# Eight transformer stages on one core: the norm's scale and shift applied to x_t instead of being folded into the weights

## The chip, the cores and the metric

The kernel runs on one core of a Trainium2 chip. The metric is the time of one execution in microseconds (us); lower is better. TensorE multiplies matrices from SBUF into its 8 banks of PSUM, ScalarE (ACT) and VectorE (DVE) read the banks and write SBUF, GpSimd (POOL) does small work in SBUF, and SyncE (SP) and ScalarE each issue DMAs on a queue of their own. Each engine works through its own program in order and waits at semaphores.

## The reference

All data is float32: 16 samples of 128 tokens with 256 features, 16 heads of 16. In shortened form:

```python
# L0: self-attention (causal and key mask), cross-attention to ctx, ReLU FFN; after each
x = layernorm(x + sublayer(x)) * g + b          # three post-norms
# L1: cross-attention, pair mask per sample      x = norm(x + attn(x, ctx)) * gamma + beta
# L2: cross-attention, scores * weights, drop    x = norm(x + attn(x, ctx)) * gamma + beta
# L3: pre-norm decoder block
x = x + cross_attn(ln1(x), ctx)
x = x + self_attn(ln2(x), causal)
x = x + gelu(ln3(x) @ w1 + b1) @ w2 + b2
```

So there are eight stages: A0 (self), A1 (ctx), F0 (FFN), A2 and A3 (ctx), A4 (ctx), A5 (self), F1 (FFN). Each stage but A0 takes as its input a normalised tensor with a scale g and a shift b per feature.

## The kernel before

**Tiling.** One sample is 128 tokens by 256 features. Six samples are in flight: the buffers of sample x (x_hat, x_sum, x_t, k_eo, v_one and so on) are those of set x mod 6, so sample x takes the buffers of sample x - 6. All weights stay in SBUF once loaded.

**One stage of one sample.** xT: TensorE transposes x_hat (two 128x128 transposes, L702) into a bank; x_t: ScalarE copies it to SBUF, feature-major (L941). An attention stage goes on with K, Q and V (L716, L709), the scores S, the row maxima on VectorE (`max`, L1088, four per sample), `high_low`, which splits the maxima into two bf16 parts, their transpose mT (L875) and m_t, the transposed scores ST, the subtraction `shift`, `exp` on ScalarE, the products PV, and oT, o_norm, nT, o_t, O. An FFN stage has H, h_t and Y instead. Then `sum`, `square`, `stats`, `root` (GpSimd), `x_hat`, and `res`, the residual for the next stage.

**Order.** Such a step is a *beat*. The order of the beats is written out by hand, one table of digits for each engine: the n-th digit names the sample whose next beat comes n-th. TENSOR holds 1607 beats, VECTOR 1239, SCALAR 1136. Each engine runs its table in order and waits for what a beat needs. PLACES gives the bank of each beat of TensorE, EXP_PLACES and OUT_PLACES the buffer of exps_t and o_raw. `sync_lane` orders SP's loads and stores in the same way; before the table starts, SP issues the first loads in the order of its program (L582 to L596).

**The folds.** `x_hat` is normalised, without scale and shift. They are folded into the weights behind them: at seven places of TensorE's order a beat `fold` multiplies a weight matrix by the shift, one column at a time (`shift_products`, L829; L833 for the values of A5), and VectorE's beat `folded` adds the result to the bias and multiplies the matrix by the scale (`fold_norm`, L1059). The folds are of A1, F0, A2, A3, A4, A5 and F1, each once for all samples. A float32 matmul shows as two in the trace, so F0's fold of 8 columns shows as 32, and A1's as 8.

**Masks.** `pair_masks` (L1067) makes the mask of A2 for one sample from two loads of int32 (eight DMAs of 64 KB into `pair_raw`, which is one buffer). SP waits until VectorE has made the mask before the next load (L611). The mask of A5 (`sxs_rows`, L1183) is made during F0's fold; SP waits for it before the first `load_weight` (L595), since both use one buffer.

Of the kernel before, what the change touches and what calls it, by code (L numbers as in the profile page):

```python
# [9 lines left out]
ALU = mybir.AluOpType  # L10
# [4 lines left out]
B, N, D, H = 16, 128, 256, 16  # L15
# [76 lines left out]
for _s in STAGES:  # L92
# [9 lines left out]
FOLDED = {"A1": ("Q",), "A2": ("Q",), "A3": ("Q",), "A4": ("Q",), "A5": ("Q", "K", "V"), "F0": ("H",), "F1": ("H",)}  # L102
FOLD_IN = {"A0": ("A1",), "A1": ("F0", "A2"), "F0": (), "A2": ("A3",), "A3": ("A4",), "A4": ("A5",), "A5": ("F1",),
           "F1": ()}

def tensor_lane(x):
    for s in STAGES:
        if x == 0:  # L110
            yield from (("fold", t) for t in FOLD_IN[s])
        yield "xT", s
        if s in FFN:
            yield from (("H", s, 0), ("H", s, 1), ("Y", s, 0), ("Y", s, 1))
            continue
        if ATTN[s]["kv"] == "self":
            yield "K", s
        yield "Q", s
        yield "S", s
        if ATTN[s]["kv"] == "self":  # L120
            yield "V", s
        yield "mT", s
        yield "ST", s
        yield "shift", s
        if ATTN[s]["feeds"]:
            yield "K", ATTN[s]["feeds"]
        yield from (("PV", s, j) for j in range(GROUPS))
        if ATTN[s]["feeds"]:
            yield "V", ATTN[s]["feeds"]
        yield from (("oT", s), ("nT", s), ("O", s))  # L130


def vector_lane(x):
    for s in STAGES:
        if x == 0:
            yield from (("folded", t) for t in FOLD_IN[s])
        if s == "F0":
            yield "pairs", "in"
        if s in ATTN:
            if ATTN[s]["kv"] == "self":  # L140
                if ATTN[s]["b"]:
                    yield "k_eo", s
            if ATTN[s]["b"] and ATTN[s]["kv"] == "self":
                yield "v", s
# [6 lines left out]
            if ATTN[s]["feeds"] and ATTN[ATTN[s]["feeds"]]["b"]:  # L151
                yield "k_eo", ATTN[s]["feeds"]
            if ATTN[s]["feeds"] and ATTN[ATTN[s]["feeds"]]["b"]:
                yield "v", ATTN[s]["feeds"]
# [7 lines left out]
def scalar_lane(x):  # L162
    for s in STAGES:
        yield "x_t", s
        if s in FFN:
            yield from (("h_t", s, 0), ("h_t", s, 1))
            yield from (("square", n) for n in LNS_AFTER[s] if n in SQUARED)
            continue
        if ATTN[s]["kv"] == "self" and not ATTN[s]["b"]:
            yield "k_eo", s  # L170
        yield "q_t", s
        if ATTN[s]["kv"] == "self" and not ATTN[s]["b"]:
            yield "v", s
        yield "m_t", s
        yield from (("exp", s, j) for j in range(GROUPS))
        feeds = ATTN[s]["feeds"]
        if feeds and not ATTN[feeds]["b"]:
            yield "k_eo", feeds
        yield "o_raw", s
        if feeds and not ATTN[feeds]["b"]:  # L180
            yield "v", feeds
        yield "o_t", s
# [3 lines left out]
def pool_lane(x):  # L186
    for s in STAGES:
        for n in LNS_AFTER[s]:
            yield "root", n
            if x == 0 and n in POST_NORM and residual_bias(FED_BY[n]):  # L190
                yield "join", n
# [4 lines left out]
def sync_lane(x):  # L196
    yield from (("load_x", "in"), ("load_ctx", "in"), ("load_pairs", "in"), ("load_weight", "in"), ("store", "out"))
# [4 lines left out]
12435112212124110021100430022203111122220001100003403041212050201010210345204142411101444411554215415541521555000400  # L202
05033001405303333131113453253520143030314010333300333314440330134444140135100001111000011432222222323240304202222003
02145215234302422222512251225544055553545054523002330000105353333433252553011035041102353011111044441544414412222452
22042255240534002121555500001550333333051333520242053050303211411411441444001344152202322243124141225555553511525005
20005033125401014011313313453052243053044031243132214244223450642166243216615645125556664666566643636172357763337764
75325427775327777677535737666642786666448878786638444488867884388786877838777767768678768673768886878888578878583974
99879698989998999968997949567666696677968695867977776775475679996999595586997498795449899988988866898896868666966865
879564a6aa999aa9999979aaaa7aaaaaa977a9a7777897a9a675a7675aaaa585aaaa6aa8a85babb8bba88889aabbbabbbbbbbab969ba997a8ba6
6b78ba866669999abaabbbabababab7ba869b69b6ba977a79babbbaba677776ab6b8798b9776b6bbbbbaabbbbaabaaa8baaa987b67ba6b69a788  # L210
6666888787a86a8686a77b78b8b86abbbbb7777899bb86b99997b69767aba896cbcc88ccaaa8888a7ccccaccc8cbcc87c8c7a9acbbc79b7da9dd
cdd9accccdadddcdcdcdcbdbbb9ddccd9dcb8caadb8dc989cccca9b8998edeecb99ededddeceeededededeceeddebed9cccdececccceadaccdee
eeceaeaaaeeeedededc9be9edeeedc9abeceab9d9edbaddde9cdddddd9feffeeffcdccfcdfffcfcfcfcefeeedffeefdfeccdbfbfceacfaafebbb
bfffedaffffffcdfcfddbafcffffceddddccddfcccfcbdfcdbcfffffeeeeefffeeeffeefcfedbecfdfbfcecebebccbeefefefffefefdfeffcecf
ecfedcccddcdddefcdfedfedcdcfffeffffdeddfcdccdfccdddfeddeeddfedfeeedfdefefdeddfffddfffffefefeefeffff
"""
VECTOR = """
11112122220000001333343404441211000002212111100000155555224122210444001110000135353315414541443333300030111141330000
04313300114222202224040403220233311552222525150000402000000225004443355333502252551011311111433114414141505533001030
00222221222224212525445515112100140420402533333332333233131110152523235505040424424244342442434340303413000040105155  # L220
51555545253545415343343542221115111525055505004434442222225555353313111402434333433666662224666165777775444445453666
76563737376288887866777746867668887777778868868688877557858558359999696666977779749896848486699999767676777988889986
66669669699665666899988688899969697757747577675776797aaaa7a69696a79a9a9a887888788aaaa8a88788a8776aa6766765aaaa8bbbbb
9999999999999baaabb9b8aaaaa8bbbbbab77b7a7869b87986bab8bb869a9a6a99b9bb6aaaaa7aababbbaba7a6a7a6666b67bba88b88b8ab99a9
799bbbbababbababbab77867778768baab86aaa68bbb8888887bbb9bb7776ccccca8bbbcbb8cc8c98a9a9a79cccdcdcddadcdcc99d9d9cdcb9cc
9aaaaaacbccbb8dddddeeeeedccceddcbce9eeddcddeeeeecceeeeededcecd9c99eeeabbbbbbdddddeeeeaedcacccddc9ccacccccecfffffcddd
feeffccfdddddddededffffefdcddcdcfccffffdffbacccccfefeeefedeedeeeffffcfededebdfdbdbeffeecfcfcfeeeeeffcffffffeeefefefc
fcfcccbcfdddffeddfefefeffcedfffffdcdcdceedefeeeddddddcfffdfdeddfffffefdeeffffef
"""
SCALAR = """  # L230
12345112212140210014131102222031220000001031420152011020432514444411011425415555251540000450333310453031311435322225
01303014130333303444043140111135000010322332402402220321405213432422225121555504545423000025330335532523150340111153
50310444441212224522454055542010001250333335031250250530231141114444314120222321442155555325200005033331524011411031
50534030434442132222415621466421616555524666666563646733377362767532527777775737536766664876448847488348878886388678
77787638676877668788887868789749987998899999969959476666968777987869765575654799996957894974999888896899866668685896
5aaa69999a97aaaaaaaa977a779a79a9a6576a5aaaa87a5a8b88abb8ba8ababbbbbbbba69ba999a9b766b676a869baaaabbbbb86ab6b97a77b77
9abbab6a7b68b9897b7bbbbabaaabaab87b6ba66669a7888868a8a6867b87777bb8bba6b79999b69b677b8acaaaccb98888cac87ccccccc8c7c8
a79cabc9bdbabbddd9cccdccaddddddcdbdcd8cdb8dc98cc99c99baeeecb9deddedcdeeeeeeededecccedccecdaaaaedeeceeaeeded9ceb9deee
dc9ecea99dbdedddadfffeeeefcdfccccdffffffedfcfdfefbbbfcbaeafcebaffffefdcfcfddddfffcfdcccfcfbcdfcdffffebeeeefefcfedbfe
dcfbecebefeeeffffefecfecccfdecddddcfedfdcedfcfffffddcccfddddfdeedfeeeedfdeddfdffffefefefefff  # L240
# [1029 lines left out]
```

## Time and profile before

| | |
|---|---|
| three runs | 1143.73, 1144.33 (median), 1145.36 us |
| profiled execution | span 1145.2 us from the first to the last instruction; the profile gives no other time of its own |
| busy | TensorE 1111.5, VectorE 685.4, ScalarE 625.0, GpSimd 210.3 us |
| DMA | 51.40 MB, 45 GB/s in the mean; 297 and 244 GB/s in the first two of 40 slices |

A row of a group of instructions has the line, the engine, the operation, out<-in with shapes, the count, then the busy time and the mean of one in ns, then the idle time of the engine before them and what ended it. In a timeline the first number is the start and the second the length, both in us; consecutive equal instructions are merged, and brackets hold the idle time before. PE is TensorE's matmuls, PEld its weight loads, SPq SP's DMA issues.

### The profile page before, as it was taken

Reading aid. Unit: us, or ns where it says so; the run is one execution under the profiler, and the core shown is the slowest. Engines: PE = TensorE matmul, PEld = TensorE weight load, DVE = VectorE, ACT = ScalarE, POOL = GpSimd, SP = SyncE. Lnnn points to the kernel's source line nnn. Section 1 sums busy time; section 2 is a strip of 40 time slices with the busy share of each in tenths; the row PEclk is TensorE's granted clock in tenths of the full one; section 3 lists DMA queues with packets and bytes.
Section 4 is the critical chain, followed back from the end, with each engine's and each line's share of the span. In section 5 each row is a group of like instructions: output and inputs, shape, how many; then the busy total and the mean of one; then the engine's idle time right before and its main releaser. Section 6 shows DMA issues by size and latency. Waiting matters only on the chain.

```text
span 1145.2 us, 38130 instructions
## 1 busy us (share of the span) xinstructions
PE 1111.5 (97%) x15540; PEld 939.9 (82%) x15540; DVE 685.4 (60%) x1919; ACT 625.0 (55%) x1586; POOL 210.3 (18%) x319
## 2 busy tenths in 40 slices
PE   8899999999999999999999999999999999999998
PEld 6788888887878888888888888778888888877787
DVE  3364657689886445444667747864545556777651
ACT  3546544435446665645555655456655555655554
POOL 0021323121221011211222113111111221211200
PEclk9989999999999999999999999999999999999999
DMA  8610001111112000100111210111010001110000
GB/s 297 244 47 24 17 9 47 51 48 48 54 41 76 16 16 16 36 8 21 30 53 57 71 48 1 48 45 48 7 30 7 21 29 53 52 48 7 3 7 15
DMA packets 35914, 51.40 MB, mean 45 GB/s; under 512 B 5024, under 2 KB 29728, under 8 KB 32800
## 3 DMA queue, kind: packets, MB, share of 16 engines
q1 hardware_dynamic: 34208, 47.12, 12.1%
q8 instruction: 128, 2.10, 0.8%
q10 hardware_dynamic: 1536, 1.84, 0.5%
q14 instruction: 42, 0.34, 0.1%
HBM read 46.84 MB, written 2.10 MB: 43 GB/s over the span
## 4 chain that ended last, share of the span: by engine, by line
PE 80%; DVE 8%; issue 7%; POOL 2%; ACT 2%; DMA 1%; SPq 0%; ACTq 0%; POOLq 0%; DVEq 0%
PE bank L716 23%; PE bank L709 21%; PE bank L816 8%; PE bank L702 7%; PE bank L753 6%; PE bank L793 6%; PE bank L769 2%; DVE neg_max L1088 2%; PE bank L780 2%; PE bank L804 2%; POOL root L653 1%; PE bank L829 1%; PE bank L742 1%; DVE weight L1208 1%; DVE weight L1202 1%
## 5 line engine op out<-in xcount | busy, mean ns | idle before, releaser
L1088 DVE TENSOR_REDUCE neg_max<-bank 128x4 f32<-128x512 f32 x320 | 202.4, 683 | 66.2 <-PE bank L753 66.1
L653 POOL TENSOR_TENSOR root<-var_eps,halves 128x1 f32<-128x1 f32 x128 | 75.5, 591 | 754.8 <-DVE var_eps L1143 715.9
L982 ACT ACTIVATE exps_t<-bank 128x512 f32<-128x512 f32 x256 | 136.3, 605 | 27.4 <-PE bank L804 26.9
L716 PE MATMUL bank<-x_t,weights_A 128*128 128x128 f32 x1024 | 139.3, 286 | 1.6 <-ACT x_t L941 1.3
L716 PEld LDWEIGHTS bank<-x_t,weights_A 128*128 128x128 f32 x1024 | 128.1, 199 | 9.4 <-ACT x_t L941 2.8
L716 PE MATMUL bank<-x_t,weights_F 128*128 128x128 f32 x1024 | 124.7, 277 | 0.3
L716 PEld LDWEIGHTS bank<-x_t,weights_F 128*128 128x128 f32 x1024 | 119.5, 192 | 5.1 <-DVE neg_max L1088 2.2
L709 PE MATMUL bank<-weights_F,exps_t 128*128 128x256 f32 x512 | 121.1, 382 | 0.0
L816 PE MATMUL bank<-exps_t,v_one 128*32 128x128 f32 x3072 | 109.4, 278 | 4.0 <-issue 2.7
L753 PE MATMUL bank<-k_eo,q_t 32*128 32x256 f32 x1536 | 105.3, 389 | 0.3 <-issue 0.3
L709 PEld LDWEIGHTS bank<-weights_F,exps_t 128*128 128x128 f32 x512 | 93.4, 190 | 12.7 <-issue 1.2
L709 PE MATMUL bank<-weights_A,q_t 128*128 128x256 f32 x384 | 99.7, 388 | 3.2 <-ACT q_t L991 3.1
L816 PEld LDWEIGHTS bank<-exps_t,v_one 128*32 128x32 f32 x3072 | 77.5, 110 | 28.1 <-issue 14.1
L1001 ACT ACTIVATE exps_t<-bank,weights_F 128x128 f32<-128x128 f32 x256 | 73.3, 371 | 45.6 <-PE bank L716 45.4
L963 ACT ACTIVATE x_hat<-x_sum,neg_mean 128x256 f32<-128x256 f32 x112 | 57.4, 513 | 69.1 <-DVE neg_mean L1133 68.1
L793 PE MATMUL bank<-q_t,k_eo 32*128 32x128 f32 x2560 | 91.3, 279 | 0.0
L941 ACT COPY x_t<-bank 128x256 f32<-128x256 f32 x128 | 46.8, 375 | 75.5 <-PE bank L702 75.1
L979 ACT ACTIVATE exps_t<-bank,key_cols 128x512 f32<-128x512 f32 x128 | 79.0, 689 | 15.3 <-PE bank L804 14.9
L1076 DVE SCALAR_TENSOR_TENSOR k_eo<-bank,parity,k_bias_A 128x256 f32<-128x256 f32 x128 | 55.9, 479 | 48.8 <-PE bank L716 43.5
L987 ACT COPY o_raw<-bank 128x512 f32<-128x512 f32 x96 | 55.8, 588 | 52.5 <-PE bank L816 44.2
L793 PEld LDWEIGHTS bank<-q_t,k_eo 32*128 32x128 f32 x2560 | 79.2, 186 | 5.6 <-issue 3.8
L709 PEld LDWEIGHTS bank<-weights_A,q_t 128*128 128x128 f32 x384 | 67.4, 191 | 13.4 <-ACT q_t L991 4.3
(113 smaller groups left out, 1730.7 us busy)
## 6 DMA issues: line engine op xcount, KB each, us to landing
weight<-in_fside SPq DMA_DIRECT2D x16, 1024.0 KB, 4.9
weights_A<-in_weights_A SPq DMA_DIRECT2D x4, 1028.0 KB, 10.3
weights_F<-in_weights_F SPq DMA_DIRECT2D x2, 2054.0 KB, 14.8
pair_raw<-in_ik SPq DMA_DIRECT2D x64, 64.0 KB, 2.0
pair_raw<-in_ik_t SPq DMA_DIRECT2D x64, 64.0 KB, 2.0
drop_raw<-in_drop SPq DMA_DIRECT2D x16, 256.0 KB, 5.2
out<-x_sum SPq DMA_DIRECT2D x16, 128.0 KB, 1.7
x_hat<-in_x SPq DMA_DIRECT2D x13, 128.0 KB, 2.1
```

Of the source, the lines that this page charges most:

```text
L653: nc.gpsimd.tensor_tensor(root[x][:], var_eps[x][:], halves[:, e:e + 1], ALU.pow).then_inc(done["root"], 1)
L702: mm = nc.tensor.matmul(dst[:, 128 * c:128 * c + 128], src[:, 128 * c:128 * c + 128], id32[:], start=True, stop=True, is_transpose=True)
L709: mm = nc.tensor.matmul(dst, left[:, c, :], right[:, c, :], start=(c == 0), stop=(c == total - 1))
L716: mm = nc.tensor.matmul(dst[:, 128 * f:128 * f + 128], w[:, c, 128 * f:128 * f + 128], tokens_t[:, c, :], start=(c == 0), stop=(c == KC - 1))
L753: mm = nc.tensor.matmul(score_bank(x, "S", s, j)[:, 256 * c:256 * c + 256], q_t[x][group_rows(j), c, :], k_eo[x][group_rows(j), c, :, :], ...
L793: mm = nc.tensor.matmul(score_bank(x, "ST", s, j)[:, 128 * n:128 * n + 128], k_eo[x][group_rows(j), n // 2, n % 2, :], q_t[x][group_rows(j ...
L816: mm = nc.tensor.matmul(bank((x, "PV", s, 0))[32 * n:32 * n + 32, 128 * j:128 * j + 128], v_one[x][:, VE * head(j, n):VE * head(j, n) + 2 ...
L963: nc.scalar.activation(x_hat[x][:], x_sum[x][:], ACT.Square, bias=neg_mean[x][:, 0:1], accum_out=squares[x][:]).then_inc(done["square"], 1)
L979: nc.scalar.activation(dst, score_bank(x, "ST", s, j)[:], ACT.Exp, bias=key_cols[:, x:x + 1], scale=DH ** -0.5).then_inc(done["exp"], 1)
L982: nc.scalar.activation(dst, score_bank(x, "ST", s, j)[:], ACT.Exp, scale=DH ** -0.5).then_inc(done["exp"], 1)
L1001: ins = nc.scalar.activation(hidden(x, s)[:, f, :], src[:, 128 * n:128 * n + 128], ACT.Gelu if FFN[s]["gelu"] else ACT.Relu, bias=b_1[s][: ...
L1088: nc.vector.tensor_reduce(neg_max[x][:, j, :], heads, AX_X, ALU.max, negate=True).then_inc(done["max"], 1)
```

## The change

The folds are gone: the beats `fold` and `folded`, `shift_products`, `fold_norm` and the waits on them. Instead ScalarE applies scale and shift as it takes x_t out of the bank, with two activations in place of one copy. The first input is loaded a second time, feature-major, straight into x_t, so xT and x_t of A0 are gone too; the other load of x is first needed by the first sum.

```diff
                 for x, kind, s, *part in SCALAR_ORDER:
                     if kind == "x_t":
-                        if s == "A0" and x >= SETS:
-                            act.wait_ge(done["H"], nth(x - SETS, "H", "F1", 1))
                         act.wait_ge(done["xT"], nth(x, "xT", s))
-                        nc.scalar.copy(x_t[x][:], bank((x, "xT", s))[:, 0:D].rearrange("p (c q) -> p c q", c=KC)
-                                       ).then_inc(done["x_t"], 1)
+                        act.wait_ge(stage_loaded[s], all_loaded(s))
+                        g, b = (column(s, LN[INPUT_LN[s]][k]) for k in ("g", "b"))
+                        for c in range(KC):
+                            ins = nc.scalar.activation(x_t[x][:, c, :], bank((x, "xT", s))[:, 128 * c:128 * c + 128], ACT.Identity,
+                                                       bias=b[:, c:c + 1], scale=g[:, c:c + 1])
+                        ins.then_inc(done["x_t"], 1)
...
+        def load_x_t(queue, x):
+            queue.dma_start(x_t[x][:], dram["x_t"][x:x + 1].rearrange("a (c p) n -> p (a c) n", p=128)
+                            ).then_inc(x_t_loaded[x], 16)
...
             def _(sp):
-                for x in FIRST[::2]:
-                    load_x(sp, x)
+                for x in FIRST:
+                    load_x_t(sp, x)
                 load_keys(sp)
                 load_stage(sp, "A1")
-                for x in FIRST[::2]:
-                    load_ctx(sp, x)
+                for x in FIRST:
+                    load_x(sp, x)
                 load_stage(sp, "F0")
...
+                    elif kind == "load_x_t":
+                        sp.wait_ge(done["H"], nth(x - SETS, "H", "F1", 1))
+                        load_x_t(sp, x)
...
                 act.dma_start(weights["A0"][:, 0:half], dram["weights_A0"][:, 0:half]).then_inc(first_loaded, 16)
-                for x in FIRST[1::2]:
-                    load_x(act, x)
                 act.dma_start(weights["A0"][:, half:], dram["weights_A0"][:, half:]).then_inc(stage_loaded["A0"], 16)
-                for x in FIRST[1::2]:
+                for x in FIRST:
                     load_ctx(act, x)
...
-                        if s in FOLDED:
-                            act.wait_ge(bias_folded, STAGES.index(s))
+                        if s in biased:
                             for c in range(KC):
                                 ins = nc.scalar.activation(q_t[x][:, c, :], src[:, c, :], ACT.Identity,
-                                                           bias=q_bias[s][:, c:c + 1])
+                                                           bias=b_q[s][:, c:c + 1])
...
+                def pair_masks(x):
+
+                    if x == PAIR_TURNS[0]:
                         shared_mask()
...
+                def part_biases(s):
+
+                    dve.wait_ge(stage_loaded[s], all_loaded(s))
+                    dve.wait_ge(parity_made, 4)
+                    for odd in range(2):
+                        nc.vector.tensor_scalar(k_bias[s][:, odd, :], b_k[s], parity[:, odd:odd + 1], None, ALU.mult
+                                                ).then_inc(keys_biased, 1)
```

The queries of A1, which have no bias, go back to one copy. The first `part_biases` of a stage runs ahead of its first k_eo. GpSimd adds b to the residual's bias (`join_shift`) at the first `root` of a norm instead of at sample 0's.

The tables are written anew, in lanes: one for a sample's chain, one for its K and V (k_eo and v), one for its pair mask. TensorE's table is the old one without the 7 folds and the 16 xT of A0, beat for beat. VECTOR and SCALAR keep their beats, in another order; EXP_PLACES runs round the three buffers, OUT_PLACES round the two; PLACES is new. Read off the new tables:

```
VectorE, first beats: max A0 of sample 1 (4), max and high_low of 1 and 2, pairs 1, max A0 of 0 (4), pairs 0,
                      high_low of 0, o_norm of 1, ...        (before: pairs 0 and 1 as beats 77 and 78)
TensorE around mT of sample 0 (before and after): S 0, V 0, ST 2, shift 2, K A1 2, mT 0, Q 3, PV 1, PV 2, ST 0, ...
SP: the pair loads in the order 1, 0, 2, 3, ...; the first ahead of the weights of A3, A4, A5 and F1, as before;
    then those weights, the wait for sxs_rows, load_weight 0, then the pair load of 0
```

## Rows read from the trace of the kernel before

**Rows 1.** The page: busy time of each engine, and the chain by engine.

```profile
PE 1111.5 (97%) x15540; PEld 939.9 (82%) x15540; DVE 685.4 (60%) x1919; ACT 625.0 (55%) x1586; POOL 210.3 (18%) x319
PE 80%; DVE 8%; issue 7%; POOL 2%; ACT 2%; DMA 1%; SPq 0%; ACTq 0%; POOLq 0%; DVEq 0%
```

**Rows 2.** Timeline of TensorE around the folds of F0, A2, A5 and F1.

```profile
56.95 4.16 PE L829 MATMUL bank<-weights_F 128*128 128x1 f32 x32
60.97 0.67 PE L702 MATMUL bank<-id,x_hat 128*128 128x128 f32 x2
61.43 1.71 PE L829 MATMUL bank<-weights_A 128*128 128x1 f32 x8
62.99 2.05 PE L716 MATMUL bank<-x_t,weights_A 128*128 128x128 f32 x8
...
242.42 1.84 PE L829 MATMUL bank<-weights_A 128*128 128x1 f32 x16
...
245.17 1.15 PE L753 MATMUL bank<-k_eo,q_t 32*128 32x256 f32 x16
...
250.56 0.44 PE L702 MATMUL bank<-id,x_hat 128*128 128x128 f32 x2 [2.09 <-DVE weights_A L1059]
...
297.87 3.73 PE L829 MATMUL bank<-weights_F 128*128 128x1 f32 x32
```

**Rows 3.** Busy time by stretch: bounds, length, engines, PEclk, DMA share, GB/s.

```profile
59.90:66.70 6.80, 6.80 (x31) 6.38 (x30) 4.55 (x11) 1.26 (x4) 2.76 (x4) 0.50 0.51 188
251.00:254.40 3.40, 3.40 (x36) 2.74 (x37) 2.77 (x5) 1.49 (x4) 0.00 (x0) 0.50 0.00 0
302.20:305.60 3.40, 3.40 (x19) 3.32 (x17) 3.37 (x8) 1.09 (x4) 1.31 (x2) 0.50 0.00 0
```

**Rows 4.** Groups by line and shape, four of ScalarE.

```profile
L982 ACT ACTIVATE exps_t<-bank 128x512 f32<-128x512 f32 x256 | 136.3, 605 | 27.4 <-PE bank L804 26.9
L955 ACT ACTIVATE q_t<-bank,q_bias_A 128x128 f32<-128x128 f32 x160 | 50.3, 369 | 38.6 <-PE bank L716 38.2
L941 ACT COPY x_t<-bank 128x256 f32<-128x256 f32 x128 | 46.8, 375 | 75.5 <-PE bank L702 75.1
L979 ACT ACTIVATE exps_t<-bank,key_cols 128x512 f32<-128x512 f32 x128 | 79.0, 689 | 15.3 <-PE bank L804 14.9
```

**Rows 5.** Who waited for line 941: us, times.

```profile
  PEld bank L716: 3.4, 9
```

**Rows 6.** Timeline of SP's queue at the start.

```profile
27.09 1.86 SPq L558 DMA_DIRECT2D pair_raw<-in_ik_t  x4
...
32.62 0.59 SPq L571 DMA_DIRECT2D rows_F<-in_rows_F  x1
```

**Rows 7.** DMAs issued from 32 to 33.2 us: count, KB each, us to landing.

```profile
weights_F<-in_weights_F SPq DMA_DIRECT2D x1, 2054.0 KB, 15.6
...
rows_F<-in_rows_F SPq DMA_DIRECT2D x1, 128.0 KB, 18.0
```

**Rows 8.** Busy time by stretch, while the loads fill the DMA engines.

```profile
36.00:44.00 8.00, 6.15 (x152) 5.26 (x148) 0.27 (x2) 5.05 (x12) 0.00 (x0) 1.00 1.04 428
```

**Rows 9.** Timeline of VectorE: high_low of sample 0, the second pair mask.

```profile
33.73 0.17 DVE L1102 TENSOR_TENSOR m_parts<-neg_max,m_parts 128x16 bf16<-128x16 f32 x1
...
112.12 0.69 DVE L1067 TENSOR_SCALAR pair_rows<-pair_raw 128x1024 bf16<-128x1024 int32 x1 [5.59 <-DMA pair_raw<-in_ik_t]
```

**Rows 10.** Timeline of TensorE: start, mT of sample 0, two waits, late in the kernel.

```profile
9.56 6.65 PE L716 MATMUL bank<-x_t,weights_A 128*128 128x128 f32 x32 [0.59 <-ACT x_t L941]
...
34.47 0.22 PE L875 MATMUL bank<-idb,m_parts 128*128 128x128 bf16 x1
...
39.35 0.41 PE L816 MATMUL bank<-exps_t,v_one 128*32 128x128 f32 x3 [1.85 <-issue]
...
113.59 0.41 PE L702 MATMUL bank<-id,x_t 128*128 128x128 f32 x2 [1.67 <-DVE x_t L1111]
...
1134.93 3.73 PE L716 MATMUL bank<-x_t,weights_F 128*128 128x128 f32 x32
```

More of the change, by code:

```diff
@@ L97, with chain_of_tensor @@
 WEIGHT_COLS = {s: MATRIX_COLS[s] + KC * len(COLUMNS[s]) for s in STAGES}
[L102 to L108, printed above, removed]
+def chain_of_tensor(x):
     for s in STAGES:
[L110 to L112 removed]
+        if s != "A0":
+            yield "xT", s
         if s in FFN:
@@ L159, in vector_lane, with keys_of_vector, masks_of_vector, chain_of_scalar @@
             yield "x_hat", n
-def scalar_lane(x):
+def keys_of_vector(x):
+    for s in ATTN:
+        if ATTN[s]["b"]:
+            yield from (("k_eo", s), ("v", s))
+def masks_of_vector(x):
+    yield "pairs", "in"
+def chain_of_scalar(x):
     for s in STAGES:
-        yield "x_t", s
+        if s != "A0":
+            yield "x_t", s
         if s in FFN:
             yield from (("h_t", s, 0), ("h_t", s, 1))
[L167 to L182, printed above, removed]
-        yield from (("square", n) for n in LNS_AFTER[s] if n in SQUARED)
-def pool_lane(x):
+        else:
+            yield "q_t", s
+            yield "m_t", s
+            yield from (("exp", s, j) for j in range(GROUPS))
+            yield "o_raw", s
+            yield "o_t", s
+        yield from (("square", n) for n in LNS_AFTER[s] if n in SQUARED)
+def keys_of_scalar(x):
+    for s in ATTN:
+        if not ATTN[s]["b"]:
+            yield from (("k_eo", s), ("v", s))
+def chain_of_pool(x):
     for s in STAGES:
@@ L275 @@
-310626461452734774747343343
-"""
-def in_turn(turns, lane):
-    left = [iter(list(lane(x))) for x in range(B)]
-    return [(x, *next(left[x])) for x in (int(digit, 16) for digit in "".join(turns.split()))]
-TENSOR_ORDER, VECTOR_ORDER, SCALAR_ORDER, POOL_ORDER, SYNC_ORDER = (
-    in_turn(t, lane) for t, lane in ((TENSOR, tensor_lane), (VECTOR, vector_lane), (SCALAR, scalar_lane),
-                                     (POOL, pool_lane), (SYNC, sync_lane)))
+01234567012345674051723674051362740561327406153740613572406143056174230651472306512034675121043675210437651046357123
@@ new lines, in in_turn @@
+def in_turn(turns, *lanes):
+    left = [iter(list(lane(x))) for lane in lanes for x in range(B)]
+    return [(n % B, *next(left[n])) for n in (SYMBOLS.index(symbol) for symbol in "".join(turns.split()))]
+TENSOR_ORDER = in_turn(TENSOR, chain_of_tensor, keys_of_tensor)
+VECTOR_ORDER = in_turn(VECTOR, chain_of_vector, keys_of_vector, masks_of_vector)
+SCALAR_ORDER = in_turn(SCALAR, chain_of_scalar, keys_of_scalar)
+POOL_ORDER = in_turn(POOL, chain_of_pool)
+SYNC_ORDER = in_turn(SYNC, loads_of_sync, pairs_of_sync, weight_of_sync)
@@ L294 @@
         NTH[_beat] = _seen[_beat[1]] = _seen.get(_beat[1], 0) + 1
-TAKEN_BY = {"fold": "folded", "xT": "x_t", "K": "k_eo", "Q": "q_t", "V": "v", "mT": "m_t", "oT": "o_norm", "nT": "o_t", "O": "sum",
+TAKEN_BY = {"xT": "x_t", "K": "k_eo", "Q": "q_t", "V": "v", "mT": "m_t", "oT": "o_norm", "nT": "o_t", "O": "sum",
             "Y": "sum", "H": "h_t"}
@@ L452, in program @@
         done = {k: sem(f"done_{k}") for k in ("xT", "K", "Q", "S", "V", "mT", "ST", "shift", "PV", "oT", "nT", "O",
-                                              "H", "Y", "fold")}
+                                              "H", "Y")}
         done |= {k: sem(f"done_{k}") for k in ("x_t", "square", "v_copy", "k_copy", "q_t", "m_t", "exp", "o_raw", "o_t", "h_t")}
-        done |= {k: sem(f"done_{k}") for k in ("pairs", "folded", "k_eo", "v", "times", "lower", "max", "high_low", "o_norm", "sum",
+        done |= {k: sem(f"done_{k}") for k in ("pairs", "k_eo", "v", "times", "lower", "max", "high_low", "o_norm", "sum",
                                                "stats", "x_hat")}
@@ L646, in join_shift, with first_root @@
                                             ALU.add).then_inc(shifts_joined, 1)
+                def first_root(n):
+                    return min(nth(y, "root", n) for y in range(B))
                 def var_root(x, n):
```

245 lines of the change are left out of this document (91 added, 154 removed).

## The prediction

> **What bounds the kernel now.** First the page: TensorE is busy 97% of the span and makes 80% of the chain that ended last; VectorE stands at 60%, ScalarE at 55% [rows 1]. So the time is the length of TensorE's queue, which it works through in a fixed order, plus what it waits. Work taken off that queue is gained whole, a delay of another engine counts only as far as TensorE stands still for it, and an edit to ScalarE or VectorE is to be judged by the beat of TensorE that waits next. Then TensorE in order of time around the folds: the fold of F0 (32 matmuls of one column) holds it from 56.95 to 60.97, that of A2 from 61.43 to 62.99, that of A5 from 242.42 to 245.17, that of F1 takes 3.73 us, and at 250.56 it had stood 2.09 us for VectorE scaling A5's weights [rows 2]. Next the granted clock: it is 0.50 (1.2 of 2.4 GHz) in three stretches of 6.8, 3.4 and 3.4 us, which begin during or behind the folds of F0, A5 and F1, with TensorE busy all the while [rows 3]. Last the start, queue by queue: SP's loads, their landings, and the first waits of VectorE and TensorE [rows 6 to 10].
>
> **The change, part by part.** The sum is made on the profiled execution, 1145.2 us, which is 0.9 above the median of the three runs (1144.33).
>
> *Folds on TensorE.* All go: F0 4.02, A2 1.56, A5 2.75, F1 3.73, and A3 and A4 with 8 matmuls each, half of A5's 16 in 1.84, so 0.9 each: 13.9 us [rows 2]. A1's (0.9) lies before the stall below and only lengthens it.
>
> *Transposes of the first input.* A pair at 60.97 held TensorE 0.46 us at half clock, so 0.23 at full [rows 2]. Ten of the sixteen sets come after the start: 2.3. Their x_t DMAs are no price there: 128 KB each, which SP may issue once TensorE is through with the old set's H, by the new table 12 to 43 of its beats ahead of the K that needs them.
>
> *Clock.* Of the 13.6 us at half clock, 1.07 (59.90 to 60.97) and 1.56 are the folds themselves; the other 11.0 would take 5.5 at full clock [rows 2, 3]. I take it that the stretches go with the folds: 5.5. Bounds 0 and 5.5.
>
> *Waits that go.* The 2.09 us for the scaling [rows 2], and 1.67 us at 113.59, where VectorE had stood 5.59 us for the second pair mask [rows 9, 10], which now comes elsewhere: 3.8.
>
> *x_t on ScalarE.* A copy of 128x256 takes 375 ns. In its place stand two activations of 128x128 with a bias and a scale column: 369 ns each with one column (L955), and a column costs 84 more at L979 than L982 has without [rows 4]. So 738 to 906 ns, 0.36 to 0.53 more; I take 0.45. ScalarE gains 112 x 0.45, loses the 16 copies of A0 and 16 times 0.36 at the queries of A1: 38 us more, 58% busy, no bound. But x_t is waited for: TensorE stood for it at 9 places before a Q, K or H matmul, and at 4 others, which two more rows of that view hold [rows 5]. These 13 come 0.45 later: 5.9 us. Bounds: 0 (hidden), and 112 x 0.45 = 50 (hidden nowhere).
>
> *The early pair masks: a new wait.* In the new table VectorE's queue runs: maxima and high_low of sets 1 and 2, **pairs(1)**, the four maxima of set 0, **pairs(0)**, high_low(0). SP's turns are pairs 1, 0, 2. pair_raw is a single buffer, so the load of pairs(0) can start only when VectorE has made pairs(1). More, it stands in SP's program behind the loads of A3, A4, A5, F1 and behind load_weight. Behind it wait high_low(0) on VectorE, then mT(0) on TensorE, and behind mT(0) everything, TensorE's order being kept.
>
> When does it land? Before, the first pair load was issued by 28.95 and F1's rows, last of the stage loads, at 32.62; these landed 18.0 us later, at 50.6, behind F1's 2 MB, which landed at 47.7 [rows 6, 7]. Ahead of pairs(0) there is now more: SP carries six x_t and six x instead of three x and three ctx, 768 KB more (ScalarE's queue carries as much as before), and load_weight with 1024 and 256 KB. That is 2.1 MB, at the 428 GB/s of the full stretch 4.9 us [rows 8]. Then its own 512 KB: 1.2 us at that rate, 5.59 where it was waited for alone [rows 9]; I take 2.2. It lands at 50.6 + 4.9 + 2.2 = 57.7 (56.7 to 61.1). The mask takes 0.69 and high_low two small operations of some 0.2 [rows 9], so mT(0) starts at 58.8 instead of 34.47 [rows 10]: TensorE is **24.3 us** late at this beat (23.3 to 27.7), whatever it gained at the start.
>
> It also starts again from a standstill of over 20 us. At 9.56, behind its first waits, 32 matmuls took 6.65 us, late in the kernel 3.73 [rows 10]: I add 2.9 for the clock. Given back: before, TensorE stood 1.85 us in this stretch with no releaser shown, and 1.53 at a second place, both while the loads filled the DMA engines [rows 8, 10]; after 57.7 those loads are done: 3.4.
>
> *Nothing or little.* Folds and biases on VectorE (off the path but for the 2.09), the bias split moved into the first k_eo, the waits on stage_loaded in x_t (landed long before), the join on GpSimd, x for the first sum (needed 10 us or more after the first scores): 0, hidden by TensorE's queue. New orders of VectorE and ScalarE and other buffers: 0, with 8 us either way, since all idle time of TensorE is 34 us [rows 1].
>
> *Sum.* Gone: 13.9 + 2.3 + 5.5 + 3.8 + 3.4 = 28.9. Added: 24.3 + 2.9 + 5.9 = 33.1. That is 4.2 us more, 1149.4 on the span and **1149** against the median (1144.33 + 4.2 = 1148.5, rounded up because the bounds of the stall reach further upward).
>
> **Rivals.**
>
> *1, not slower: the second pair load lands early.* One mechanism: landing time, one for one. At 53.5 us the change breaks even; if VectorE finds the masks ready there is no stall and no restart, the 3.4 us of gaps stay, A1's fold is gained: 28.9 - 3.4 + 0.9 - 5.9 = 20.5 less, 1124. For it: when SP had nothing else, the load needed 5.59 us from release to landing [rows 9], and SP's issues are cheap. Against: SP's landings followed its issue order throughout the start, F1's weights before its rows [rows 7], and 2 MB more would have to pass in no time.
> The Trainium skill ("DMA: Bandwidth & Descriptors", section "Queues, rings and completion order") speaks for this rival: completion is not first-in-first-out per issuing engine, and each DMA engine only drains its own ring in order. By that rule a small load could report ahead of a large one; the landings named just above don't show it.
>
> *2: the clock stretches stay.* They would not be due to the folds but to where the queue is thin, and return elsewhere: 5.5 us not gained, 1154. For it: TensorE is busy for the whole of each stretch [rows 3]. Against: each begins during a fold of 16 or 32 one-column matmuls or at most 6 us behind it.
> The Trainium skill ("TensorE: Matmul & The Clock Gate", Part 1) lets the clock follow how busy TensorE is; by that alone folds that keep it busy cost no clock, which is this rival. The rows have the clock fall with TensorE busy 6.80 of 6.80 us, so busy time by the profile is not the whole of it.
>
> *3: x_t late at many places.* If 40 of the 112 delay TensorE instead of 13, 12 us more, 1161. For it: two columns per activation, and a VectorE order that is new. Against: only 13 waits now.
>
> **How the numbers follow.** This kernel's runs tell about 0.2% from no change: 1142.0 to 1146.6. My forecast, stall and returned folds, has 0.55, its own range 1141 to 1158 (stall 23.3 to 27.7, orders 8 either way): 0.07 of it faster, 0.13 same, 0.35 slower. Rival 1 has 0.25, faster; rivals 2 and 3 0.10 each, slower. Faster 0.32, same 0.13, slower 0.55. The range 1130 to 1162 leaves out most of rival 1 at its full price and a little of rival 3.
>
> **What would show it.** Right: VectorE's first two pair masks idle before them for a DMA, the second ending near 58; TensorE standing over 20 us ahead of the transposed maximum of set 0, then a slow stretch; no one-column matmuls and no half clock at 251 and 302; x_t in 0.75 to 0.9 us, with some more waits on it. Wrong: the second mask made before 45, or idle time of TensorE past 70 us above 35 us, which would put the loss in the orders and not in the start.

## The result and the profile after

The changed kernel takes 1192.26 us (median of 4 runs, 1189.25 to 1196.45) beside 1144.03 us for the kernel before (1143.16 to 1145.36): 48.2 us more, a ratio of 1.042 [1.040, 1.045]. Forecast were 1149 us and a range of 1130 to 1162. The direction was right, the size far off. The profiled execution is the slowest of the four (1196.45 us).

The page of the changed kernel: the two rows that answer to [rows 1] (busy time; chain by engine), and of its picture of the span in 40 slices TensorE's busy tenths and granted clock.

```profile
PE 1103.3 (92%) x15392; PEld 927.1 (78%) x15392; DVE 674.0 (56%) x1892; ACT 657.0 (55%) x1666; POOL 211.0 (18%) x319
...
PE   7199999989889999999998999989999999999998
...
PEclk9589999989989999999999999999999999999999
...
PE 26%; issue 4%; DVE 2%; ACT 1%; POOL 1%; POOLq 0%; ACTq 0%; DVEq 0%
```

TensorE works 8.2 us less than before and stands 57.6 us more: idle time is span less busy time, 1194.6 - 1103.3 = 91.3 us, against 1145.2 - 1111.5 = 33.7. So the whole loss is standing. Past 70 us TensorE stands 58.3 us (length less its busy time), where it stood 24.7 before; after, then before, from 70 us to the end:

```profile
70.00:1194.60 1124.60, 1066.32 (x14821) 895.11 (x14816) 659.67 (x1842) 637.34 (x1624) 209.45 (x307) 0.99 0.10 31
70.00:1145.20 1075.20, 1050.46 (x14758) 887.04 (x14756) 656.63 (x1822) 595.83 (x1515) 203.89 (x300) 1.00 0.10 32
```

The second slice (30 to 60 us) holds the largest single piece.

That piece, in the timelines of TensorE, of VectorE and (last fence) the DMAs issued from 33 to 52 us with their count, KB each and us to landing:

```profile
33.77 0.62 PE L780 MATMUL bank<-idb,causal_rows 32*128 32x128 bf16 x16 [6.50 <-DVE neg_max L1056]
...
58.82 0.27 PE L858 MATMUL bank<-idb,m_parts 128*128 128x128 bf16 x1 [20.92 <-DVE m_parts L1070]
58.94 2.05 PE L720 MATMUL bank<-x_t,weights_A 128*128 128x128 f32 x8
```

```profile
30.98 0.69 DVE L1152 TENSOR_SCALAR sxs_rows<-drop_raw 128x1024 bf16<-128x1024 uint8 x1 [11.77 <-DMA drop_raw<-in_sxs_t]
32.33 0.69 DVE L1023 TENSOR_SCALAR pair_rows<-pair_raw 128x1024 bf16<-128x1024 int32 x1 [0.65 <-DMA pair_raw<-in_ik_t]
...
57.69 0.69 DVE L1023 TENSOR_SCALAR pair_rows<-pair_raw 128x1024 bf16<-128x1024 int32 x1 [22.27 <-DMA pair_raw<-in_ik_t]
...
58.50 0.17 DVE L1070 TENSOR_TENSOR m_parts<-neg_max,m_parts 128x16 bf16<-128x16 f32 x1
```

```profile
weights_F<-in_weights_F SPq DMA_DIRECT2D x1, 2054.0 KB, 15.6
...
drop_raw<-in_drop SPq DMA_DIRECT2D x1, 256.0 KB, 21.6
pair_raw<-in_ik SPq DMA_DIRECT2D x4, 64.0 KB, 17.3
pair_raw<-in_ik_t SPq DMA_DIRECT2D x4, 64.0 KB, 9.1
rows_F<-in_rows_F SPq DMA_DIRECT2D x1, 128.0 KB, 18.1
```

This is the forecast stall, link by link: mT of sample 0 starts at 58.82 (forecast 58.8; 34.47 before [rows 10]), behind VectorE's second mask, which waited 22.27 us for its load. F1's weights land after the same 15.6 us as in [rows 7], and the pair load behind them.

One link the forecast did not have. The first `pair_masks` also makes the mask of A5 (`sxs_rows`), so this one has come early too: VectorE stood 11.77 us for its load, and TensorE 6.50 us at 33.77. In this run that adds nothing to mT of sample 0, which waits for the second mask anyway.

What the forecast did not have is the rest. Who TensorE waited for (total us, times, longest), over the whole span:

```profile
PE bank L858 <- DVE m_parts L1070: 32.0, 6, 20.9
PE bank L706 <- DVE x_hat L1146: 13.1, 18, 2.0
PE bank L720 <- ACT x_t L923: 7.6, 14, 1.4
PE bank L780 <- DVE neg_max L1056: 7.2, 3, 6.5
```

m_parts stands for 11 us beside the stall, and x_hat holds TensorE up at 18 places; both come from VectorE. Set against the same beats before, mT of sample 0 is 24.4 us late; the lag of the mT beats falls to 14.3 at 322 us and then grows in steps to 49.7 at the last of them: a loss of about 35 us far from the start, in one stand of 7.17 us and many small ones.

The granted clock, in windows (bounds, length, busy time of TensorE, its weight loads, VectorE, ScalarE, GpSimd, clock, DMA share, GB/s): four of the slow stretches of after, then the times of two of the three of [rows 3].

```profile
40.40:64.30 23.90, 5.48 (x73) 4.86 (x73) 0.95 (x3) 1.96 (x5) 0.00 (x0) 0.50 0.68 235
...
262.20:269.10 6.90, 5.34 (x32) 4.54 (x33) 4.11 (x9) 1.43 (x4) 2.93 (x4) 0.51 0.01 4
327.10:337.30 10.20, 6.16 (x61) 4.93 (x65) 3.76 (x10) 0.36 (x2) 1.65 (x2) 0.50 0.08 10
596.70:600.20 3.50, 3.50 (x33) 3.27 (x29) 0.90 (x2) 0.12 (x1) 0.90 (x2) 0.51 0.13 36
251.00:254.40 3.40, 3.40 (x20) 2.99 (x19) 1.91 (x8) 0.49 (x3) 0.00 (x0) 1.00 0.01 2
302.20:305.60 3.40, 3.20 (x26) 2.65 (x23) 3.06 (x10) 0.27 (x1) 0.00 (x0) 1.00 0.01 2
```

At 251 and 302 us the clock is full; but the same beats run some 18 us later here, and other stretches are at half clock. Most lie where TensorE stands: for a DMA 3.56 us at 260 to 264, for m_parts 7.17 us up to 331.14:

```profile
331.14 0.27 PE L858 MATMUL bank<-idb,m_parts 128*128 128x128 bf16 x1 [7.17 <-DVE m_parts L1070]
```

Two do not: at 84.70 and at 596.70 TensorE is busy for the whole 3.50 us at half clock, without a fold.

### The profile page after: what moved, and what is told of

Read it like the earlier page. It is cut to its first block and busy times, and to the rows that moved or that the text cites. A ratio compares the mean times of both kernels' runs of the same rounds, so it can differ in the third digit from the quotient of the medians.

```text
span 1194.6 us, 37671 instructions
## 1 busy us (share of the span) xinstructions
PE 1103.3 (92%) x15392; PEld 927.1 (78%) x15392; DVE 674.0 (56%) x1892; ACT 657.0 (55%) x1666; POOL 211.0 (18%) x319
## 5 line engine op out<-in xcount | busy, mean ns | idle before, releaser
L827 PEld LDWEIGHTS bank<-exps_t,v_one 128*32 128x32 f32 x3072 | 78.1, 111 | 26.3 <-issue 11.7
L804 PE MATMUL bank<-q_t,k_eo 32*128 32x128 f32 x2560 | 93.7, 282 | 0.0
L1044 DVE SCALAR_TENSOR_TENSOR k_eo<-bank,parity,k_bias_A 128x256 f32<-128x256 f32 x128 | 55.9, 478 | 60.8 <-PE bank L720 55.6
L923 ACT ACTIVATE x_t<-bank,weights_A 128x128 f32<-128x128 f32 x160 | 64.7, 462 | 46.3 <-PE bank L706 46.3
L1099 DVE CUSTOM_DVE_ANT_0 x_sum<-bank,x_hat 128x256 f32<-128x256 f32 x80 | 33.8, 423 | 94.0 <-PE bank L713 93.4
```

Of the source, the lines that this page charges most:

```text
L804: mm = nc.tensor.matmul(score_bank(x, "ST", s, j)[:, 128 * n:128 * n + 128], k_eo[x][group_rows(j), n // 2, n % 2, :], q_t[x][group_rows(j ...
L827: mm = nc.tensor.matmul(bank((x, "PV", s, 0))[32 * n:32 * n + 32, 128 * j:128 * j + 128], v_one[x][:, VE * head(j, n):VE * head(j, n) + 2 ...
L923: ins = nc.scalar.activation(x_t[x][:, c, :], bank((x, "xT", s))[:, 128 * c:128 * c + 128], ACT.Identity, bias=b[:, c:c + 1], scale=g[:, c ...
```

## The experiments

Fourteen variants were timed, each beside runs of the kernel before, whose medians lie between 1143.99 and 1145.59 us; the ratios are to the runs beside. A difference between two variants that were not timed side by side is uncertain by that 1.6 us.

**Old orders.** After's code; the tables of VectorE, ScalarE, GpSimd and SP and the places of banks and buffers are those of before, with the folds and A0's xT and x_t struck out.

```diff
-VECTOR = """ 1111212222H0000G013333434044412110002121121100000h55555... (after)
+VECTOR = """ 11112122220000013333434044412110002212111100000h55555... (the order of before, written in after's lanes); SCALAR, POOL, SYNC, PLACES, EXP_PLACES, OUT_PLACES likewise
```

> The change with the orders of before: same code as the changed kernel, but the tables of VectorE, ScalarE, GpSimd and SP and the bank and buffer places are those of the kernel before, without the folds and the transposes of the first input (SP's with the x_t load behind the x load). TensorE's order is the same in all three. Theory A, the new orders of VectorE and ScalarE cost what is left beyond the start stall of 24.3: no stall at the start, and the folds are gained; 1144 - 13.9 - 0.9 - 2.3 - 5.5 - 2.1 + 5.9 = 1125 (1118 to 1132). Theory B, x_t takes 0.43 us longer and TensorE now waits for it and its followers at many places: the 24.3 and 2.9 of the start go, the rest of the loss stays; 1192 - 27 = 1165 or more. Theory C, the clock, slowed by TensorE's short waits, is most of it: between them, with half-clock stretches past 100 us.

Measured 1148.69 us (ratio 1.0034 [1.0020, 1.0049]). 43.6 of the 48.2 us go with the tables, but the code that was forecast to gain 20 in them (rival 1's sum) loses 4. That is above the range of theory A and far below theory B; it lies where theory C had it, but with only 6.8 us at half clock in the profile, less than before. TensorE's waits here:

```profile
PE bank L706 <- DVE x_hat L1146: 1.5, 4, 0.5
...
PE bank L858 <- DVE m_parts L1070: 1.0, 2, 0.7
```

Of the 18 waits on x_hat 4 are left, of the 32.0 us on m_parts 1.0.

**Late masks.** After, only VectorE's two early masks moved.

```diff
 VECTOR_ORDER, two beats of 1232 moved:
-max, high_low of 1 and 2, pairs 1, max A0 of 0 (4), pairs 0, high_low of 0, ...
+max, high_low of 1 and 2, max A0 of 0 (4), high_low of 0, ..., x_hat LN1 of 0, pairs 1, pairs 0, ...
```

> The changed kernel with one edit: VectorE's beats pairs 1 and pairs 0 stand behind x_hat of sample 0's LN1, about where they stood before, instead of beats 11 and 16. All else of the new orders stays. If the start stall is worth what the trace shows at mT of sample 0 (24.4 us late, plus 4 to 7 us of half clock behind it): 1192 - 24 - 3 = 1165 (1160 to 1170) by theory A and by theory B alike; the rest, some 20 us over before, must then show as waits past 250 us. If the stall only hides other waits of the start: 1180 or more.

Measured 1171.05 (1.0222 [1.0197, 1.0247]), 1 us above the forecast range: the early masks, with the mask of A5 that moves with them, cost 21.2 us. Left are 22.4 us above the old orders, in the same code: the price of the other new tables and places. The longest waits that the old orders don't have are for VectorE:

```profile
PE bank L706 <- DVE x_hat L1146: 12.5, 17, 1.9
PE bank L858 <- DVE m_parts L1070: 11.1, 5, 7.2
```

**Mask ahead of the weights.** After with its early masks; the second pair load moved in SP's program.

```diff
                 load_pairs(sp, PAIR_TURNS[0])
+                sp.wait_ge(done["pairs"], nth(PAIR_TURNS[0], "pairs", "in"))
+                load_pairs(sp, PAIR_TURNS[1])
                 for s in ("A3", "A4", "A5", "F1"):
                     load_stage(sp, s)
```

> After, with its early masks, but SP waits for the first mask right behind its load and issues the pair load of 0 ahead of the weights of A3, A4, A5 and F1 and of load_weight instead of behind them. Theory A (the stall is the load's place behind 2 MB of stage loads, as the forecast had it): the first mask is made at 33, the second load lands near 41, mT of sample 0 starts at 42 instead of 58.8, 1176 (1171 to 1181). Rival B (it is the load's own issue and the full DMA engines, wherever it stands): mT of 0 at 52 or later, 1186 or more.

Measured 1174.06 (1.0259 [1.0234, 1.0285]). VectorE's masks in its timeline:

```profile
32.62 0.69 DVE L1025 TENSOR_SCALAR pair_rows<-pair_raw 128x1024 bf16<-128x1024 int32 x1 [0.75 <-DMA pair_raw<-in_ik_t]
...
39.44 0.69 DVE L1025 TENSOR_SCALAR pair_rows<-pair_raw 128x1024 bf16<-128x1024 int32 x1 [3.73 <-DMA pair_raw<-in_ik_t]
```

The same load, ahead of the weights of A3, A4, A5 and F1 and of load_weight (7.8 MB) instead of behind them, is waited for 3.73 us instead of 22.27, and 18.2 us come back. The stall was the load's place in SP's program. The 6.50 us for the first mask stay (6.71 here).

**Two activations alone.** Before, folds and orders kept; x_t taken by two activations with a column of ones and one of zeros.

```diff
-nc.scalar.copy(x_t[x][:], bank((x, "xT", s))[:, 0:D].rearrange("p (c q) -> p c q", c=KC)).then_inc(done["x_t"], 1)
+for c in range(KC):
+    ins = nc.scalar.activation(x_t[x][:, c, :], bank((x, "xT", s))[:, 128 * c:128 * c + 128], ACT.Identity,
+                               bias=plain[:, 0:1], scale=plain[:, 1:2])
+ins.then_inc(done["x_t"], 1)
```

> The kernel before with one edit: x_t is taken out of the bank by two activations of 128x128 with a bias column of zeros and a scale column of ones in place of one copy; folds and orders stay. This is the price of the longer x_t by itself. By the prediction's step (13 places times 0.45): 1144 + 5.9 = 1150 (1147 to 1154). Theory B: 1165 or more. If hidden everywhere: 1144.

Measured 1161.91 (1.0141 [1.0118, 1.0165]): 17.1 us, three times the term of the sum. The group of ScalarE, then who TensorE's matmuls and its weight loads waited for:

```profile
L947 ACT ACTIVATE x_t<-bank,plain 128x128 f32<-128x128 f32 x256 | 101.8, 458 | 72.5 <-PE bank L706 68.2 <-issue 4.0
```

```profile
PE bank L720 <- ACT x_t L947: 8.1, 19, 1.9
...
PEld bank L720 <- ACT x_t L947: 19.8, 42, 2.3
```

The weight loads wait for x_t at 42 places where they had waited at 9 [rows 5]. Rival 3 had named 40.

**One copy, twice.** The same edit the other way round (one copy; scale and shift left out), in after and in the run with the old orders.

> The changed kernel with x_t taken out of the bank by one copy, as before; scale and shift of the norm are left out of the computation. Theory A (orders): 13 to 20 waits shorter by 0.43 us, 1192 - 8 = 1184 (1178 to 1190). Theory B (x_t's length): most of what is lost past the start comes back, 1192 - 25 = 1167 or less.

> The code of after in the orders of before (as the run with the old orders), and x_t taken by one copy; scale and shift of the norms are left out. Theory A (the two activations cost in the old orders what they cost on the kernel before alone, 17 us): 1148.7 - 17 = 1132 (1128 to 1135), so that the folds and the transposes of the first input give back 13 us. Theory B (they cost the 9 us that one copy gave back in the new orders): 1140 (1137 to 1143), and the folds gave back only 5. Waits on x_t before Q, K and H: back to about 4 us.

In after 1183.32 (1.0329 [1.0305, 1.0354]): 8.9 us back. In the old orders 1132.5 (0.9898 [0.9885, 0.9911]): 16.2 us back. The price of x_t depends on the tables: where TensorE stands for VectorE anyway, part of it is hidden. The second run also gives what folds and first input return without any of the added costs: 11.7 us. Its stretches at half clock, in windows:

```profile
102.50:109.30 6.80, 6.39 (x44) 4.93 (x44) 1.43 (x6) 1.35 (x4) 0.00 (x0) 0.50 0.28 80
235.70:239.10 3.40, 3.40 (x19) 3.13 (x16) 2.63 (x6) 1.00 (x3) 2.41 (x3) 0.51 0.00 0
286.90:293.70 6.80, 5.85 (x28) 5.80 (x29) 6.73 (x15) 1.38 (x5) 1.45 (x2) 0.50 0.00 0
```

17.0 us at half clock without a single fold, against 13.6 before: rival 2. This profiled execution had a mean granted clock of 0.992; the other four of the run had 0.995, which is about 11 us at half clock (an estimate: twice 0.5% of 1132 us).

**First input alone.** Before, and only the feature-major load of x with A0's transposes and copies struck out.

```diff
+load_x_t(sp, x) for the first six and behind each load_x of SYNC; K, Q and V of A0 wait for x_t_loaded
-("xT", "A0") of TENSOR, ("x_t", "A0") of SCALAR
```

> Before, and of the change only the first input: x loaded feature-major into x_t as well, the 16 transposes of A0 and their copies gone; folds, one copy per x_t and all other orders kept. Theory A (start earlier by 4 us as in after, and 10 transposes of 0.23 us later on): 1144.8 - 6 = 1138.5 (1135 to 1141). Rival B (the earlier start is lost at the next loads, only the transposes count): 1142.5 (1141 to 1145).

Measured 1140.75 (0.9967 [0.9954, 0.9980]): 3.4 us less than before, below the 6 of theory A and just above the 2.3 of the sum. It is the one variant that leaves nothing out and beats the kernel before clear of the noise.

**Halves of x_t.** In the old orders, the products of the first 128 features wait for the first activation alone.

```diff
-for f in range(count):
-    for c in range(KC): ...
+for c in range(KC):
+    pe.wait_ge(x_half if c == 0 else done["x_t"], nth(x, "x_t", s))
+    for f in range(count): ...
```

> The code of after in the orders of before (1148.7), and TensorE's Q, K and H take x_t half by half: all products of the first 128 features wait for the first activation alone, those of the second 128 for the second; nothing is left out. Theory A (x_t costs by the 0.43 us that the pair ends later, at the places where TensorE has nothing queued ahead): the first activation ends as early as the copy did, most of 17 us come back: 1135 (1131 to 1140). Rival B (x_t costs by the time that it takes in ScalarE's queue, so that q_t, exp and o_t behind it come later): 1145 or more.

Measured 1149.93 (1.0054 [1.0042, 1.0066]): nothing gained. The timelines of ScalarE and TensorE at one such place say why theory A was not tested:

```profile
970.83 0.81 ACT L930 ACTIVATE x_t<-bank,weights_A 128x128 f32<-128x128 f32 x2 [2.92 <-PE bank L707]
```

```profile
971.68 1.16 PE L723 MATMUL bank<-x_t,weights_A 128*128 128x128 f32 x8 [0.56 <-ACT x_t L930]
```

Q still starts only as the pair ends (970.83 + 0.81 = 971.64). In the old places 46 of the 112 beats behind an x_t write the very bank of its transpose, and so wait for both halves to be read; the Q of this row (sample 15, A1) is one of them, with bank 7 for both. The Trainium skill ("PSUM — Partial Sum Buffer", "Summary: rules for kernel authors") has matmuls go to another bank than the one being read; the next run does so.

**Halves and other banks.** PLACES written anew: each beat takes the bank that has been free longest; 19 such beats are left.

> The run with x_t taken half by half (1149.9 us), with other banks: there 46 of the 112 products behind an x_t had the very bank of its transpose and so waited for both activations all the same; here each beat of TensorE takes the bank that has been free longest, and 19 are left. Theory A (x_t costs by the end of the pair, at those places): 1143 (1139 to 1146). Rival B (it costs by the time it takes in ScalarE's queue): 1147 or more.

Measured 1144.43 (0.9993 [0.9975, 1.0011]), 5.5 us less. The weight loads' wait for x_t in the two runs:

```profile
PEld bank L723 <- ACT x_t L930: 13.5, 31, 1.3
```

```profile
PEld bank L723 <- ACT x_t L930: 1.4, 3, 0.7
```

Almost all of that wait is gone, but of the 16.2 us only a third. It is no clean test, since 1544 of the 1744 places differ and bring waits of their own. The rest of the price was not found; that later beats in ScalarE's queue shift is a guess. It is the whole change at no loss and no gain.

**Which table?** VectorE's, then ScalarE's table alone written after the new one, inside the old orders; and two repairs of VectorE's new table.

```diff
-VECTOR or SCALAR of the run with the old orders
+of the beats whose input is there (by that run's trace), the one that the new table has first
```

> The run with the old orders (1148.7 us), with VectorE's table alone written anew: whenever VectorE comes free it takes, of the beats whose input is there by the durations of that run's trace, the one that the new table has first. All other tables, banks and buffers stay old. Theory A (VectorE's order is most of what the new tables cost): 1168 or more (1165 to 1185), with stands for x_hat and m_parts. Rival B (ScalarE's order or the banks): 1153 or less.

> The run with the old orders (1148.7 us), with ScalarE's table alone written anew by the same rule (of the beats whose input is there, the one that the new table has first). Theory A (VectorE's order is most of it): 1155 (1149 to 1160). Rival B (ScalarE's order is most of it): 1165 or more.

> After with the late masks (1171.05 us), with VectorE's table written anew: of the beats whose input is there, the one that its new table has first, so that it does not stand for the head of its table while another beat is ready. All else as in after. Theory A (part of the cost is that VectorE stands for the wrong beat): 1161 (1157 to 1165). Rival B (it is which beats come first, which this keeps): 1168 or more.

> After with the two masks moved behind the first stage (at 106 and 113 us, where nothing waits behind them), and 52 beats of VectorE's new order that TensorE stood for moved ahead of work that was not awaited, each no further than to the time at which its input was there in the run with the late masks (1171.05). Tables of ScalarE, GpSimd, the banks and buffers stay as in after. Theory A (VectorE's order is what the new tables cost): the stands for those beats, some 20 us with the clock behind them, go: 1151 (1147 to 1157). Rival B (the cost is ScalarE's order, or the new banks, and the stands come again one beat on): 1165 or more.

Measured: VectorE's alone 1198.21 (1.0460 [1.0437, 1.0482]), 49.5 us worse; ScalarE's alone 1166.38 (1.0181 [1.0151, 1.0212]), 17.7 worse; the re-sorted new table 1165.64 (1.0179 [1.0163, 1.0194]), 5.4 better than the late masks; the 52 moved beats 1179.48 (1.0307 [1.0292, 1.0323]), 8.4 worse. By these numbers both theory A of VectorE's run and rival B of ScalarE's hold, which exclude each other: each half-exchange costs about as much as all tables together or more (22.4), so they are not terms that add up. Banks, buffers and the tables of GpSimd and SP were not exchanged alone; their share is open. TensorE's waits with VectorE's table exchanged, then with the 52 beats moved:

```profile
PE bank L780 <- DVE v_one L1161: 8.7, 5, 3.8
...
PE bank L827 <- DVE k_eo L1044: 4.5, 1, 4.5
```

```profile
PE bank L706 <- DVE x_hat L1146: 23.5, 18, 4.5
...
PE bank L858 <- DVE m_parts L1070: 2.0, 2, 1.7
```

In the first, beats come late that had been in time, or late by 1.3 us at most, under either whole table (k_eo, v). In the second the 11.1 us on m_parts became 2.0, and the 12.5 on x_hat 23.5: the stand moved to another beat. That these were pushed back by the moved ones is the likely reason. Of the two repairs of one engine's queue, one lost 8.4 us and one gained 5.4; neither gave back the 22.4.

**Refit.** The run with halves and other banks, the tables of VectorE and ScalarE refitted by the durations of the old orders' trace.

```diff
-VECTOR, SCALAR, EXP_PLACES, OUT_PLACES of the run with halves and other banks
+569 of 1232 beats of VECTOR and 447 of 1120 of SCALAR changed
```

> The run with x_t half by half and other banks (1144.4 us), with the tables of VectorE and ScalarE refitted to this code: some 570 and 450 places differ, each move one that lets TensorE stand less by the durations of the old orders' trace. TensorE's own table stays. Theory A (the loss beyond the first stage lies in how the tables fit the code, not in the change of x_t as such): 1137 (1132 to 1141), below before and below the run with the first input alone. Rival B (two activations per x_t cost too much under any table): 1143 or more.

Measured 1173.73 (1.0253 [1.0231, 1.0275]): 29 us worse. By the number it falls to rival B, but it does not test it, since the same code stands at 1144.43 under unfitted tables. Here the durations of one trace did not make a better table. The longest stand has no beat to blame: TensorE waits here 4.10 us in the first stage, with no releaser shown.

```profile
38.95 1.87 PE L808 MATMUL bank<-q_t,k_eo 32*128 32x128 f32 x27 [4.10 <-issue]
```

## Why the prediction was wrong

The steps of the sum beside what the runs gave:

| step | forecast | measured |
|---|---|---|
| first input | -2.3 | -3.4 (before to first input alone) |
| folds: TensorE's work, clock, wait for scaling | -13.9 - 5.5 - 2.1 = -21.5 | -8.3 (first input alone to old orders with one copy) |
| x_t | +5.9 | +16.2 in the old orders, 17.1 on before |
| new tables, masks apart | 0 ± 8 | +22.4 (old orders to late masks) |
| early masks: stall and clock, less 3.4 and 1.7 of waits that go | 24.3 + 2.9 - 5.1 = +22.1 | +21.2 (late masks to after) |
| together | +4.2 | +48.1 |

The measured column runs through one ladder of kernels, so that its sum must come out, and a step between runs that were not side by side is uncertain by up to 1.6 us; what is independent is 17.1 beside 16.2 and the 18.2 us that the moved load gave back.

*The stall: right.* Place, mechanism and size; the run with the load moved confirms the reason. That rival 1 failed follows from the same rows: the small pair loads landed behind the large one. But "SP's landings followed its issue order throughout the start" was misread, in the trace of before already. DMAs issued from 10 to 14 us, SP's `rows_A` at 9.85 and the four of `in_sxs` behind it:

```profile
rows_A<-in_rows_A SPq DMA_DIRECT2D x1, 512.0 KB, 18.0
drop_raw<-in_sxs SPq DMA_DIRECT2D x4, 16.0 KB, 14.2
```

The four, issued at 10.36 to 12.89, landed by 26.3, `rows_A` at 27.8. In after, the 256 KB of `drop_raw`, issued at 34.30, landed at 55.9, behind pair loads that were issued later (34.84 to 37.03, landed by 54). The Trainium skill ("DMA: Bandwidth & Descriptors", section "Queues, rings and completion order") has no first-in-first-out completion per issuing engine, and these rows agree; no 2 MB load was overtaken, which rival 1 needed. Nor were SP's issues cheap there: the eight of the pair load took 16.0 us. And the 2.9 us for the clock came out by luck. It was the price of 32 slow matmuls at 9.56, a stretch for which the trace of before has the full clock:

```profile
9.50:16.20 6.70, 6.64 (x36) 6.52 (x40) 0.05 (x1) 2.06 (x6) 0.00 (x0) 1.00 1.02 349
```

What slowed them is open. In after TensorE works 5.48 us at half clock up to 64.30, which costs half of that, 2.7 (an estimate).

*New orders: the step that failed.* "0, with 8 us either way, since all idle time of TensorE is 34 us" used the idle time of before as a bound on both sides. It bounds only what a new order can gain. What it can lose has no bound in a trace of before: a queue that is busy 97% [rows 1] has its inputs ready because the other engines' orders fit it, and TensorE stands for every beat that comes late by more than its slack. 22.4 us here, 49.5 with one table exchanged. The prediction's own test, idle time past 70 us above 35 us, came out on that side: 58.3 us, spread over the kernel (gaps of over 50 ns come to 17.9 us from 100 to 400, 19.8 to 800 and 14.1 behind). It would have put the loss in the orders and not in the start; it lay in both, 22.4 and 21.2.

*x_t: the mechanism right, the size wrong.* The pair takes 0.81 us where the copy took 0.375, as forecast (0.45 more), with this group in after:

```profile
L923 ACT ACTIVATE x_t<-bank,weights_A 128x128 f32<-128x128 f32 x160 | 64.7, 462 | 46.3 <-PE bank L706 46.3
```

But it was charged only at the 13 places where TensorE had already waited. Beats that had been in time by less than 0.45 us became late too: 42 places wait where 9 had, and 17.1 / 0.43 is about 40 of the 128 pairs of that run. That is the number of rival 3, which had been given 0.10. With halves and other banks that wait all but went and only 5.5 us came back, so how the rest comes about is open.

*Folds and clock: half right.* TensorE's busy time falls by 1106.7 - 1093.3 = 13.4 us from the run with the first input alone to the old orders with one copy, as the 13.9 had it; "work taken off that queue is gained whole" did not hold, since the time fell by 8.3. Its idle time rises by 7.4 (span less busy, 39.7 against 32.3), which no step and no rival had; that the folds had covered waits of the beats behind them fits this, but no run shows it. And in these two profiles the clock gives nothing: both have 17.0 us at half clock, at other times than before. This was rival 2, at 0.10. With the 0.995 of the other four executions up to 3 of the 5.5 us may have come back (an estimate).

*Range.* It left out that several unlikely costs come together: rivals 2 and 3, at least in large part, and a third, unbounded term happened all at once, while the forecast had them as alternatives.

## What to carry to other kernels

Idle time of a packed engine bounds what a new order can give, never what it can take: where a change rewrites the tables of the engines around it, run the new code under the old tables before judging either. A longer operation on a feeding engine is to be charged at all beats whose slack is below the added time, not only at those that wait already. And a load needed early belongs ahead of large ones in its queue's program: here its place alone was 18 us.

## What was not expected of the hardware

- Half clock needed no fold: with the folds gone 17.0 us of it lay at other times in one variant, and 6.8 us in another (the old orders, 52.0 to 55.4 and 236.3 to 239.7). It also differs from execution to execution of one kernel, and the time with it: the ten of the old orders had a mean granted clock from 0.998 (1145.59 us) to 0.993 (1151.47 us). One profile does not price it.
- Issuing took longer behind large loads. In SP's timeline of after, eight pair DMAs of 64 KB take 4.8 us to issue (24.78 to 29.63, DMA share 0.80), and ten us later the eight of the next mask, behind the stage loads, 16.0 (34.84 to 50.87, DMA share 1.00):

```profile
24.78 2.89 SPq L554 DMA_DIRECT2D pair_raw<-in_ik  x4
27.71 1.92 SPq L554 DMA_DIRECT2D pair_raw<-in_ik_t  x4
...
34.84 6.78 SPq L554 DMA_DIRECT2D pair_raw<-in_ik  x4
41.66 9.21 SPq L554 DMA_DIRECT2D pair_raw<-in_ik_t  x4
```

- The choice of the bank alone can undo a finer wait: by halves and old banks nothing was gained, by halves and other banks 5.5 us.
